# Local layers of a two-part attention kernel: four heads per tile in halves, a longer stream, and the softmax division moved to the output

## The chip, the cores and the metric

The kernel runs on the eight cores of one Trainium2 chip. All cores run the same program, each on its own 256 of 2,048 tokens plus the tokens before them that it needs, and they don't talk to each other. The metric is the device time of the slowest core, in microseconds (us). A core has a matmul engine (TensorE, PE in the profile), three others for vectors (VectorE or DVE, ScalarE or ACT, GpSimd or POOL), and SyncE (SP), whose queue issues the DMAs.

## The reference, cut to what matters

```python
x = L0_attn_x                                   # (1, 2048, 128)
h = layernorm(x) * (1 + ca) + sa
x = x + ga * causal_attention(h)                # 16 heads of 64, full causal: part 1
h = layernorm(x) * (1 + cb) + sb
for i in range(6):                              # DEPTH = 6: part 2, the local layers
    h = local_attn(shift_tokens(h), Wqkv[i], q_scale[i], k_scale[i], Wo[i]) + h
    h = ffn(shift_tokens(h), ...) + h           # layernorm, 128 -> 2 x 341, gelu, -> 128
x = x + gb * h

def local_attn(x, Wqkv, qs, ks, Wo):
    q, k, v = split(x @ Wqkv)                   # 16 heads of 64
    q, k = q / norm(q) * qs, k / norm(k) * ks   # norm over the 64 of a head
    q = q * cos * scale + rotate_half(q) * sin * scale
    k = k * cos / scale + rotate_half(k) * sin / scale
    # windows of 32: a query sees its own 32 keys back; softmax(8 q k) v
    return out @ Wo
```

rotate_half(q) is (-q2, q1) for the two halves q1, q2 of a head's 64 dimensions.

## The kernel before, in words

Part 1 (`causal_attention`) fills the first 526 us and is not touched but for its last DMAs (`load_first`). Part 2 (`windowed_layers`) is the subject. Everything in it is held transposed, features on the 128 partitions and tokens on the columns.

**Phases.** A layer l has two spans of tokens (s = 0, 1) and each span two groups of eight heads (g = 0, 1): 24 phases (l, s, g), numbered p = 0 to 23. A late span is two blocks of 96 queries; an early one is one to three blocks of 66 to 84. A block with one group of heads is an item; there are 50 items j.

**Tiles.** Before the items of a phase, its q and k are made in 8 tiles (`TILES`): tile i holds one pair of heads (64 + 64 partitions), q if i is even and k if odd, for all columns w of the span (w is 66 to 240, and 32 more for k). For each tile PE projects x by the weights (`left`) and by the same weights with each head's halves swapped (`right`, from a second weight array `turned2`), L1203. ACT squares `left` (L1118). PE adds the squares within a head by a matmul with `pairones` (L1210). ACT turns the sum into 1/norm by Ln and Exp (L1126, L1131). DVE multiplies both projections by the head scale and the cos or sin table (L1351, two instructions). POOL adds the two products (L1094). DVE multiplies by 1/norm and writes `qk` (L1360). So 192 tiles in all.

**Items.** For each item: PE makes the scores of eight heads over the mask (L1234, L1239). DVE takes the maximum and subtracts it (L1368, L1372). ACT takes Exp. In the step "divide" DVE sums each row (L1378), takes the reciprocal of the 8 sums per query (L1382), and POOL multiplies the probabilities by it (L1102). PE then transposes them in two halves ("turn", L1248), ACT copies them out (L1163), PE multiplies by the values ("weigh", L1261), and ACT copies the result to `aoT` (L1155).

**Order.** `layers_steps` writes one list of steps by hand, and every engine goes through it in order, with semaphores between the engines. Each item has five places; at each place `fill` lets in some pieces of the tile stream of the next phases and one piece of the feed-forward net. A phase (l, s, 0) may start its tiles only after the step ("down", l-1, s), which ends the layer before for that span; then nearly the whole phase is let in at once, a burst. `SLACK` says how many places ahead of its phase a stream should be done. In this list, for the even phases from 8 to 18, 10 other steps lie between the last rescale of the phase and its scores.

**SP.** It loads the weights of layers 0 and 1 at the start of part 2, then waits for `xa_ready` (the end of layer l-2) and loads those of layer l. It has nothing else to do in part 2.

Of the kernel before, what the change touches and what calls it, by code (L numbers as in the profile page):

```python
# [144 lines left out]
def layer_weights(keep):  # L145

    return (keep["shared_b"][:].rearrange("p (u f) -> p u f", u=2), keep["shared_a"][:].rearrange("p (u f) -> p u f", u=2),
            keep["shared_c"])


def load_qk(sp, io, keep, l):
    wqk, wturn, _ = layer_weights(keep)
    arrived = keep["qk_in"][l % 2]
    sp.dma_start(keep["qkcols"][:, l % 2, :], io["qkcols"][l, :, :]).then_inc(arrived, 16)
    sp.dma_start(wqk[:, l % 2, :], io["Wqkv2"][l, :, 0:2 * INNER]).then_inc(arrived, 16)
    sp.dma_start(wturn[:, l % 2, :], io["turned2"][l, :, :]).then_inc(arrived, 16)


def load_first(sp, io, keep):
    sp.dma_start(keep["edge"][:], io["edge"]).then_inc(keep["tables_in"], 16)  # L160
    sp.dma_start(keep["pairones"][:], io["pairones"]).then_inc(keep["tables_in"], 16)
    for k in range(4):
        sp.dma_start(keep["shared_c"][:, k, :], io["rope2"][k]).then_inc(keep["tables_in"], 16)
    load_qk(sp, io, keep, 0)
# [593 lines left out]
TILES = HEADS_AT_ONCE  # L758
# [12 lines left out]
SLACK = 3  # L771
# [46 lines left out]
def layers_steps():  # L818
# [47 lines left out]
    for j, (p, k) in enumerate(ITEMS2):  # L866
        for place in range(SLOTS):
# [29 lines left out]
def counts_of(kind, *args):  # L897

    return {"project": ["pair"], "gate": ["gate", "pair"], "gelu": ["gelu"], "squares": ["side"], "output": ["output", "side"],
# [29 lines left out]
def windowed_layers(nc, io, keep):  # L929

    with ExitStack() as ctx:
# [17 lines left out]
        wqk, wturn, tables = layer_weights(keep)  # L949
# [6 lines left out]
        qkcols, pairones, edge, qk_in, tables_in = (keep[k] for k in ("qkcols", "pairones", "edge", "qk_in", "tables_in"))  # L956
        maskq = sb("maskq", [BQ, 1 + len(BORDERS), BK])
        maskqb = sb("maskqb", [BQ, 1 + len(BORDERS), 4, BK], BF16)
        identb2 = sb("identb2", [P, P], BF16)
        qk = sb("qk", [P, PHASE_BUFFERS, TILES, SPAN_MAX + WIN])  # L960
        square = sb("square", [P, TILE_BUFFERS, SPAN_MAX + WIN])
        logs = sb("logs", [P, SPAN_MAX + WIN])
        rnorm = sb("rnorm", [P, TILE_BUFFERS, SPAN_MAX + WIN])
        parts = sb("parts", [P, TILE_BUFFERS, 2, SPAN_MAX + WIN])
        rot = sb("rot", [P, TILE_BUFFERS, SPAN_MAX + WIN])
# [61 lines left out]
        def tile_no(p, i):  # L1027
            return TILES * p + i
# [575 lines left out]
```

## Time and profile before

| | |
|---|---|
| median of 3 runs | 1192.53 us (1191.96 to 1202.55) |
| profiled execution, its own time | 1188.36 us |
| its span on the slowest core (core 1) | 1186.6 us; cores 1182.0 to 1186.6 |
| busy, share of the span | PE 975.6 us (82%), DVE 815.6 (69%), ACT 605.1 (51%), POOL 445.3 (38%) |
| part 2 | from about 526 us to the end |
| DMA, mean over the span | 53 GB/s; 31579 packets |

The span is the time from the first to the last instruction of a core; the time of the execution is 1.8 us more. Busy time is the union of an engine's instructions. An instruction's own duration overlaps that of the next one a little, so the pitch of several in a row (the length of a merged row, divided by its count) is the better price of one.

### The profile page before, as it was taken

How to read it: one execution, taken by the hardware profiler on the slowest of the kernel's cores; microseconds unless marked ns; L12 is line 12 of the kernel's file. 1: busy time of each engine (PE TensorE's matmuls, PEld its weight loads, DVE VectorE, ACT ScalarE, POOL GpSimd, SP SyncE). 2: the span in 40 equal slices, each digit the busy share in tenths (PEclk: the TensorE clock that was granted, in tenths of full speed). 3: DMA queues.
4: the chain of work that ended last, by engine and by line, in shares of the span. 5: the costliest groups of instructions: out<-in, count | busy, mean ns of one | idle time of the engine just before them, and what ended most of it. 6: DMA issues, size and time to landing. Idle time of an engine off the chain costs nothing. (4 is left out here: it accounts for less than half of the span.)

```text
span 1186.6 us, 17617 instructions; the slowest of 8 cores (1182.0 to 1186.6 us)
## 1 busy us (share of the span) xinstructions
PE 975.6 (82%) x5604; PEld 651.9 (55%) x5604; DVE 815.6 (69%) x1414; ACT 605.1 (51%) x1272; POOL 445.3 (38%) x454
## 2 busy tenths in 40 slices
PE   6659888988998899977888988888788888886875
PEld 2335445544554455525665866666566666664754
DVE  2756785678567857546786878787877777864672
ACT  3414344434443444435564766657676576564641
POOL 1203663366437635543341433233233232321220
PEclk9969899989998999989998999999999899997885
DMA  6174115311631253214000030003003002100000
GB/s 197 29 162 85 27 40 126 84 27 39 131 71 27 55 119 73 103 52 135 1 2 1 1 120 7 1 1 126 1 2 125 1 2 87 39 2 0 1 1 5
DMA packets 31579, 62.53 MB, mean 53 GB/s; under 512 B 7584, under 2 KB 17022, under 8 KB 27518
## 3 DMA queue, kind: packets, MB, share of 16 engines
q1 hardware_dynamic: 31488, 61.40, 19.9%
q8 instruction: 47, 0.77, 0.3%
q14 instruction: 44, 0.36, 0.1%
HBM read 29.79 MB, written 0.13 MB: 25 GB/s over the span
## 5 line engine op out<-in xcount | busy, mean ns | idle before, releaser
L422 ACT ACTIVATE pt<-ps 128x460 f32<-128x460 f32 (+3 forms) x256 | 129.9, 521 | 215.6 <-PE ps L555 139.4
L348 POOL TENSOR_TENSOR keysum<-pt,keysum 128x460 f32<-128x460 f32 (+3 forms) x148 | 167.4, 1131 | 117.7 <-ACT pt L422 108.1
L1094 POOL TENSOR_TENSOR rot<-parts 128x192 f32<-128x192 f32 (+6 forms) x192 | 113.4, 593 | 244.1 <-DVE qk L1360 123.3
L1351 DVE SCALAR_TENSOR_TENSOR parts<-ps,qkcols,shared_c 128x224 f32<-128x224 f32 (+12 forms) x384 | 140.5, 411 | 90.1 <-ACT square L1118 79.9
L669 DVE TENSOR_REDUCE mpart<-ps 128x1 f32<-128x1024 f32 (+3 forms) x128 | 140.1, 1117 | 86.1 <-PE ps L529 77.5
L1102 POOL TENSOR_TENSOR probs<-probs,rden_l 96x1024 f32<-96x1024 f32 (+4 forms) x50 | 86.8, 1736 | 178.0 <-DVE rden_l L1382 178.0
L1203 PE MATMUL ps<-xa,shared_b 128*128 128x224 f32 (+12 forms) x384 | 107.8, 364 | 38.8 <-DVE parts L1351 19.3
L554 PE MATMUL ps<-qx,kx 128*128 128x460 f32 (+3 forms) x256 | 116.2, 454 | 18.1 <-ACT qm L440 9.9
L573 PE MATMUL ps<-pt,vv 128*64 128x460 f32 (+3 forms) x512 | 112.5, 552 | 0.0
L529 PE MATMUL ps<-kx,qx 128*128 128x512 f32 (+3 forms) x256 | 89.5, 436 | 26.6 <-DMA km<-shared_a 9.6
L1210 PE MATMUL ps<-square,pairones 128*128 128x224 f32 (+12 forms) x384 | 101.2, 347 | 2.6 <-DVEq L1394 1.1
L1203 PE MATMUL ps<-xa,shared_a 128*128 128x224 f32 (+12 forms) x384 | 100.5, 345 | 0.0
L1203 PEld LDWEIGHTS ps<-xa,shared_b 128*128 128x128 f32 x384 | 67.8, 202 | 58.4 <-DVE parts L1351 32.8
L555 PE MATMUL ps<-qm,km 66*128 66x460 f32 (+3 forms) x256 | 93.5, 365 | 0.0
L554 PEld LDWEIGHTS ps<-qx,kx 128*128 128x128 f32 x256 | 50.2, 196 | 78.3 <-issue 55.7
L1131 ACT ACTIVATE rnorm<-logs,lncols 128x192 f32<-128x192 f32 (+6 forms) x192 | 87.2, 454 | 8.9 <-DVE qk L1360 2.9
L1118 ACT ACTIVATE square<-ps 128x192 f32<-128x192 f32 (+6 forms) x192 | 61.4, 320 | 48.8 <-PE ps L1203 47.3
L1360 DVE SCALAR_TENSOR_TENSOR qk<-rnorm,rot 128x192 f32<-128x192 f32 (+6 forms) x192 | 81.5, 446 | 4.4 <-ACT rnorm L1131 3.2
L1126 ACT ACTIVATE logs<-ps,lncols 128x192 f32<-128x192 f32 (+6 forms) x192 | 80.2, 418 | 5.5 <-PE ps L1210 3.4
L1210 PEld LDWEIGHTS ps<-square,pairones 128*128 128x128 f32 x384 | 67.3, 196 | 21.3 <-issue 12.7
L688 DVE TENSOR_TENSOR keysum<-pt,keysum 128x460 f32<-128x460 f32 (+2 forms) x76 | 71.8, 944 | 7.3 <-ACT pt L422 6.4
L529 PEld LDWEIGHTS ps<-kx,qx 128*128 128x128 f32 x256 | 47.2, 202 | 48.5 <-issue 31.8
(148 smaller groups left out, 1761.2 us busy)
## 6 DMA issues: line engine op xcount, KB each, us to landing
kx<-shared_a SPq DMA_DIRECT2D x24, 256.0 KB, 3.0
kx<-shared_b SPq DMA_DIRECT2D x24, 256.0 KB, 3.4
km<-shared_a SPq DMA_DIRECT2D x24, 256.0 KB, 4.0
shared_b<-in_Wqkv SPq DMA_DIRECT2D x6, 1024.0 KB, 7.1
shared_a<-in_turned SPq DMA_DIRECT2D x6, 1024.0 KB, 9.4
qx<-shared_c SPq DMA_DIRECT2D x64, 64.0 KB, 2.8
wv_l<-in_Wqkv SPq DMA_DIRECT2D x6, 512.0 KB, 10.1
wo_l<-in_Wo SPq DMA_DIRECT2D x6, 512.0 KB, 11.3
```

Source lines behind the costliest of these rows:

```text
L348: nc.gpsimd.tensor_tensor(out, new, old, ALU.mult if first else ALU.add).then_inc(summed[False], 1)
L422: nc.scalar.activation(pt[:, (KB * n + kb) % PT_BUFFERS, q], score_bank(x)[:, q], ACT.Exp, scale=DH ** -0.5).then_inc(pt_ready, 1)
L529: mm = nc.tensor.matmul(slot(n)[:, c0 - k0:c1 - k0], qx[u][:, i * P:(i + 1) * P], kx[u][:, c0:c1], start=True, stop=c1 < keys)
L554: nc.tensor.matmul(bank[:, q0:CH], kx[u][:, keys], qx[u][:, q0:CH], start=True, stop=False)
L555: mm = nc.tensor.matmul(bank[:, q0:CH], km[u][:, keys], qm[u][:, q0:CH], start=False, stop=not own)
L573: nc.tensor.matmul(out_bank(h)[DH * half:DH * half + DH, q], vv[:, b, h % GROUP, :], pt[:, (KB * h + b) % PT_BUFFERS, q], start=b < 2, sto ...
L669: nc.vector.tensor_reduce(mpart[:, h % 2, i, k:k + 1], slot(n)[:, 0:k1 - k0], AX.X, ALU.max)\
L1094: nc.gpsimd.tensor_tensor(rot[:, tile_no(p, i) % TILE_BUFFERS, 0:cols], parts[:, t % TILE_BUFFERS, 0, 0:cols], parts[:, t % TILE_BUFFERS, ...
L1131: nc.scalar.activation(rnorm[:, tile_no(p, i) % TILE_BUFFERS, 0:cols], logs[:, 0:cols], ACT.Exp, scale=-0.5, bias=lncols[:, 2:3])\
L1203: mm = nc.tensor.matmul(out(use), w[:, l % 2, f:f + P], xa[l % 2][:, c0:c0 + cols], start=True, stop=True)
L1210: nc.tensor.matmul(side(n["side"])[:, 0:cols], pairones[:], square[:, tile_no(p, i) % TILE_BUFFERS, 0:cols], start=True, stop=True).then_i ...
L1351: ins = nc.vector.scalar_tensor_tensor(out=parts[:, t % TILE_BUFFERS, r, 0:cols], in0=src(use), scalar=qkcols[:, l % 2, k:k + 1], in1=tabl ...
```

## The change

Three edits in part 2.

1. A tile now holds four heads ("quad") with 32 partitions each, and the two halves of the heads side by side: `[128, 2, w]`. q and k of two quads make 4 tiles per phase, 96 in all. Both halves come from projections by the plain weights, so the swapped weights are gone; the turned product reads the other half (`::-1`). The squares of the two halves are added by POOL (`norm2`) and summed per head by a matmul with `headones`. Tables with the head scales multiplied in are made by POOL, 8 per layer, two at the start of each phase and the 8 of layer 0 at the start. As the scores still need a head's 64 dimensions on 64 partitions, the rescaled tile goes to `halfrows`, and SP moves it to `qk` with 8 DMAs per quad.
2. `SLACK` is 5 instead of 3.
3. The step "divide" is gone. In "weigh", PE first sums the transposed probabilities by a matmul with ones, and DVE takes the reciprocal of the sums, now 128 partitions by 4 x queries columns, and multiplies the weighed values by it on the way to `aoT` (in place of ACT's copy).

The weights are loaded by `load_qk` with 4 DMAs per layer in runs of 32 elements.

```diff
 def load_qk(sp, io, keep, l):
-    sp.dma_start(keep["qkcols"][:, l % 2, :], io["qkcols"][l, :, :]).then_inc(arrived, 16)
-    sp.dma_start(wqk[:, l % 2, :], io["Wqkv2"][l, :, 0:2 * INNER]).then_inc(arrived, 16)
-    sp.dma_start(wturn[:, l % 2, :], io["turned2"][l, :, :]).then_inc(arrived, 16)
+    for role in range(2):
+        for f in range(2):
+            split = io["Wqkv2"][l, :, role * INNER:(role + 1) * INNER].rearrange("d (h f e) -> d h f e", h=HEADS, f=2)
+            sp.dma_start(wqk[:, l % 2, 2 * role + f].rearrange("p (h e) -> p h e", h=HEADS), split[:, :, f, :]).then_inc(arrived, 16)
...
-TILES = HEADS_AT_ONCE
+QUADS = HEADS_AT_ONCE // GROUP
+TILES = 2 * QUADS
-SLACK = 3
+SLACK = 5
...
+        if k == 0 and l + 1 < DEPTH:
+            steps += [("tables", l + 1, 2 * (2 * s + g) + f) for f in range(2)]
...
-            elif place == 3:
-                steps.append(("divide", j))
-                if turned < j:
-                    turn(1)
+            elif place == 3 and turned < j:
+                turn(1)
...
 # SP
+            def move(p, d):
+                quad, w = QUADS * p + d, tile_cols(p, 1)[1]
+                sp.wait_ge(rescaled, tile_no(p, 2 * d + 2))
+                if p >= PHASE_BUFFERS:
+                    sp.wait_ge(scores_full, sum(q <= p - PHASE_BUFFERS for q, _ in ITEMS2))
+                for r in range(GROUP):
+                    for f in range(2):
+                        row = DH * (r % 2) + HALF * f
+                        sp.dma_start(qk[row:row + HALF, p % PHASE_BUFFERS, 2 * d + r // 2, :, 0:w],
+                                     halfrows[HALF * r:HALF * r + HALF, quad % 2, :, f, 0:w]).then_inc(moved[quad % 2], 16)
+            load(0)
+            load(1)
+            for n, (kind, *args) in STEPS2:
+                if kind == "rescale" and args[1] % 2:
+                    move(args[0], args[1] // 2)
+                elif kind == "down" and args[1] == 1 and args[0] + 2 < DEPTH:
+                    sp.wait_ge(xa_ready, 1 + 2 * (args[0] + 1))
+                    load(args[0] + 2)
...
 # POOL
+            for m in range(8):
+                make_tables(0, m)
-            for x in (xa[1], xb, gelu, hidden):
+            for x in (xa[1], xb, gelu, hidden, halfrows):
                 ins = nc.gpsimd.memset(x[:], 0.0)
             ins.then_inc(cleared, 1)
...
+                    nc.gpsimd.tensor_tensor(norm2[:, u, 0:cols], square[:, t % 2, 0, 0:cols], square[:, t % 2, 1, 0:cols], ALU.add).then_inc(norm2_ready, 1)
+                    nc.gpsimd.tensor_tensor(rot[:, u, :, 0:cols], parts[:, u, 0, :, 0:cols], parts[:, u, 1, ::-1, 0:cols], ALU.add).then_inc(added, 1)
...
 # PE, scores of the first item of a phase
-                        pe.wait_ge(rescaled, tile_no(p, TILES))
+                        for arrived in moved:
+                            pe.wait_ge(arrived, 16 * MOVE_DMAS * (p + 1))
...
 # PE, weigh
+                    for r in range(2):
+                        mm = nc.tensor.matmul(side(n["side"])[DH * r:DH * r + DH, 0:4 * queries].rearrange("p (c q) -> p c q", c=4), ones64[0:keys, :],
+                                              probsT[0:keys, j % 2, 4 * r:4 * r + 4, 0:queries], start=True, stop=True)
+                    mm.then_inc(side_full, 1)
...
 # DVE
-                    for r, src in ((0, left), (1, right)):
-                        k = 2 * (i % 2) + r
-                        ins = nc.vector.scalar_tensor_tensor(
-                            out=parts[:, t % TILE_BUFFERS, r, 0:cols], in0=src(use), scalar=qkcols[:, l % 2, k:k + 1],
-                            in1=tables[:, k, c0:c0 + cols], op0=ALU.mult, op1=ALU.mult)
+                    for r in range(2):
+                        ins = nc.vector.tensor_tensor(parts[:, t % TILE_BUFFERS, r, :, 0:cols], halves(use),
+                                                      tables[l % 2][:, 2 * (i % 2) + r, :, c0:c0 + cols], ALU.mult)
...
+                    nc.vector.reciprocal(rden[:, 0:4 * queries], side(n["side"])[:, 0:4 * queries]).then_inc(side_free[n["side"] % 2], 1)
+                    v.wait_ge(side_free[n["side"] % 2], n["side"] // 2 + 1)
+                    v.wait_ge(weighed, j + 1 + 3)
+                    nc.vector.tensor_tensor(aoT[:, PHASES[p][2], :, q0:q0 + queries], sum_bank[:, 0:4 * queries].rearrange("p (c q) -> p c q", c=4),
+                                            rden[:, 0:4 * queries].rearrange("p (c q) -> p c q", c=4), ALU.mult).then_inc(aoT_ready, 1)
```

## Rows read from the trace of the kernel before

**Rows 1.** Busy us of PE, PEld, DVE, ACT, POOL by stretch, clock, DMA; sum over 600-1100.
```profile
700.00:800.00 100.00, 86.00 (x660) 67.35 (x659) 81.18 (x164) 64.17 (x150) 34.97 (x41) 0.98 0.11 38
1000.00:1100.00 100.00, 79.29 (x540) 62.74 (x539) 66.56 (x159) 56.37 (x139) 27.65 (x39) 0.88 0.12 38
sum 500.00, PE 418.23 PEld 326.05 DVE 381.30 ACT 314.77 POOL 158.76; mean PE 83.65 PEld 65.21 DVE 76.26 ACT 62.95 POOL 31.75
```
**Rows 2.** Groups of instructions, part 2: count, busy us, mean ns, idle before, releasers.
```profile
L1351 DVE SCALAR_TENSOR_TENSOR parts<-ps,qkcols,shared_c 128x224 f32<-128x224 f32 (+12 forms) x384 | 140.5, 411 | 90.1 <-ACT square L1118 79.9 <-POOL rot L1094 4.4 <-issue 3.6
L1203 PE MATMUL ps<-xa,shared_b 128*128 128x224 f32 (+12 forms) x384 | 107.8, 364 | 38.8 <-DVE parts L1351 19.3 <-DVE xa L1331 9.3 <-DVE xa L1438 5.9
...
L1203 PE MATMUL ps<-xa,shared_a 128*128 128x224 f32 (+12 forms) x384 | 100.5, 345 | 0.0
...
L1360 DVE SCALAR_TENSOR_TENSOR qk<-rnorm,rot 128x192 f32<-128x192 f32 (+6 forms) x192 | 81.5, 446 | 4.4 <-ACT rnorm L1131 3.2 <-POOL rot L1094 1.0 <-DVE xb L1391 0.2
L1126 ACT ACTIVATE logs<-ps,lncols 128x192 f32<-128x192 f32 (+6 forms) x192 | 80.2, 418 | 5.5 <-PE ps L1210 3.4
...
L1378 DVE TENSOR_REDUCE den<-probs 96x8 f32<-96x1024 f32 (+4 forms) x50 | 55.5, 1110 | 2.9
...
L1382 DVE RECIPROCAL rden_l<-den 96x8 f32<-96x8 f32 (+4 forms) x50 | 9.9, 199 | 1.7
```
**Rows 3.** Instructions around the start of phase 10: start, length, operation, count.
```profile
816.74 0.81 DVE L1351 SCALAR_TENSOR_TENSOR parts<-ps,qkcols,shared_c 128x224 f32<-128x224 f32 x2 [0.24 <-ACT square L1118]
...
817.46 1.69 DVE L1360 SCALAR_TENSOR_TENSOR qk<-rnorm,rot 128x192 f32<-128x192 f32 x4
...
823.69 0.74 DVE L1351 SCALAR_TENSOR_TENSOR parts<-ps,qkcols,shared_c 128x192 f32<-128x192 f32 x2 [0.71 <-ACT square L1118]
...
824.20 0.60 PE L1234 MATMUL ps<-maskqb,identb 96*96 96x512 bf16 x2
...
825.93 1.22 DVE L1368 TENSOR_REDUCE negmax<-ps 96x8 f32<-96x1024 f32 x1
```
**Rows 4.** Small DVE instructions of the first 40 us, by form: busy us, mean ns.
```profile
L622 DVE RECIPROCAL ccol<-ccol 128x1 f32<-128x1 f32 x1 | 0.2, 164 | 0.0
...
L623 DVE TENSOR_TENSOR ccol<-ccol 128x1 f32<-128x1 f32 x1 | 0.2, 159 | 0.0
...
L628 DVE TENSOR_TENSOR cols<-modc,ps 128x1 f32<-128x1 f32 x1 | 0.1, 146 | 0.0
```
**Rows 5.** SP's DMAs that fill qx in part 1: issue ns, then us to landing.
```profile
L307 SPq DMA_DIRECT2D qx<-shared_c x16: 507/575/607, 46.3 to 411.2; - x16
...
DMA to landing us min/median/max: 1.9/2.8/4.3
```
**Rows 6.** SP's queue while it loads the weights of layer 3.
```profile
807.06 0.33 SPq L154 DMA_DIRECT2D qkcols<-in_qkcols  x1
...
810.82 4.71 SPq L1061 DMA_DIRECT2D w<-in_W  x1
...
816.55 0.42 SPq L1064 DMA_DIRECT2D ffcols<-in_ffcols  x1
```
**Rows 7.** The start of part 2, in order of time.
```profile
526.21 0.53 POOL L1077 MEMSET xa<- 128x513 f32 x1 [7.88 <-POOLq L169]
...
527.78 0.70 POOL L1077 MEMSET hidden<- 128x720 f32 x1
...
529.22 0.65 DVE L1399 TENSOR_TENSOR center<-x1T,ps 128x480 f32<-128x480 f32 x1 [2.17 <-PE ps L1283]
```
**Rows 8.** Groups of instructions on POOL in part 1, by form.
```profile
L332 POOL TENSOR_TENSOR roped<-parts 128x512 f32<-128x512 f32 x15 | 20.3, 1356 | 69.5 <-DVE parts L650 69.5
```
**Rows 9.** The matmul with ones of part 1: ns min/median/max.
```profile
L579 PE MATMUL ps<-keysum,ones x32: 547/549/654, 113.8 to 519.6; 128*128 128x460 f32 x32
```
**Rows 10.** Groups on DVE in part 2, by form: the centred values of the feed-forward net.
```profile
L1407 DVE TENSOR_TENSOR center<-center,rstd_l 128x192 f32<-128x192 f32 x6 | 6.3, 1054 | 5.5 <-ACT rstd_l L1176 5.5
...
L1417 DVE TENSOR_SCALAR xn<-center,ffcols 128x192 f32<-128x192 f32 x6 | 2.3, 379 | 0.2
```

More of the change, by code:

```diff
@@ L897, in counts_of @@
 def counts_of(kind, *args):
-    return {"project": ["pair"], "gate": ["gate", "pair"], "gelu": ["gelu"], "squares": ["side"], "output": ["output", "side"],
+    return {"project": ["pair"], "gate": ["gate", "pair"], "gelu": ["gelu"], "squares": ["side"], "output": ["output", "side"], "weigh": ["side"],
             "mean": ["side"], "variance": ["side"], "values": ["side"], "normalise": ["ln"], "down": ["down", "side"]}.get(kind, [])
@@ L947, in windowed_layers @@
         xb = sb("xb", [P, XCOLS])
-        wqk, wturn, tables = layer_weights(keep)
+        wqk, raw_tables = layer_weights(keep)
+        tables = [keep["shared_b"][:].rearrange("p (k f c) -> p k f c", k=4, f=2), sb("tables1", [P, 4, 2, CH])]
         wv = sb("wv_l", [P, 2, INNER])
@@ L1145, in _ @@
                         .then_inc(side_free[n["side"] % 2], 1)
-                elif kind == "weigh":
-                    j, = args
-                    p = ITEMS2[j][0]
-                    g = PHASES[p][2]
-                    q0, queries, _ = block_cols(j)
-                    act.wait_ge(weighed, j + 1 + 3)
-                    if p >= 2 and ITEMS2[j][1] == 0:
-                        act.wait_ge(xb_ready, p - 1)
-                    nc.scalar.activation(aoT[:, g, :, q0:q0 + queries],
-                                         sum_bank[:, 0:4 * queries].rearrange("p (c q) -> p c q", c=4), ACT.Copy).then_inc(aoT_ready, 1)
                 elif kind == "turn":
@@ L1199, in _ @@
                     use = n["pair"]
-                    f = (i % 2) * INNER + (4 * g + i // 2) * P
+                    quad = (QUADS * g + i // 2) * P
                     wait_pair_free(pe, use)
-                    for out, w in ((left, wqk), (right, wturn)):
-                        mm = nc.tensor.matmul(out(use), w[:, l % 2, f:f + P], xa[l % 2][:, c0:c0 + cols], start=True, stop=True)
+                    for f in range(2):
+                        mm = nc.tensor.matmul(halves(use)[:, f, :], wqk[:, l % 2, i % 2 * 2 + f, quad:quad + P], xa[l % 2][:, c0:c0 + cols], start=True, stop=True)
                     mm.then_inc(pair_full, 1)
@@ L1207, in _ @@
                     cols = tile_cols(p, i)[1]
-                    pe.wait_ge(squared, tile_no(p, i) + 1)
+                    pe.wait_ge(norm2_ready, tile_no(p, i) + 1)
                     wait_free(pe, side_free, n["side"])
-                    nc.tensor.matmul(side(n["side"])[:, 0:cols], pairones[:], square[:, tile_no(p, i) % TILE_BUFFERS, 0:cols], start=True, stop=True).then_inc(side_full, 1)
+                    nc.tensor.matmul(side(n["side"])[:, 0:cols], headones[:], norm2[:, tile_no(p, i) % TILE_BUFFERS, 0:cols], start=True, stop=True).then_inc(side_full, 1)
                 elif kind == "values":
@@ L1316, in _ @@
             nc.vector.memset(means[:], 1.0 / DIM)
+            nc.vector.memset(ones64[:], 1.0)
+            nc.vector.memset(headones[:], 0.0).then_inc(ones_cleared, 1)
+            v.wait_ge(ones_cleared, 1)
+            for r in range(GROUP):
+                nc.vector.memset(headones[HALF * r:HALF * r + HALF, HALF * r:HALF * r + HALF], 1.0)
             nc.vector.memset(lncols[:, 0:1], EPS)
```

122 lines of the change are left out of this document (70 added, 52 removed).

## The prediction

> **What bounds the kernel now.** I read the busy time by stretch first [rows 1]. Over the 500 us from 600 to 1100, PE is busy for 418 and DVE for 381 us, ACT for 315, POOL for 159. PE and DVE are both near their limit, and neither is there alone. Then the groups of part 2 [rows 2]: the largest idle time on DVE, 90.1 us, stands before the products `parts`, and 79.9 of it ends with ACT's square, which waits for PE's projection. So DVE carries the work, and the latency of PE to ACT to DVE at each tile adds the gaps. Last the timeline at the start of a phase [rows 3]: within a burst of tiles DVE goes from one instruction to the next. A DVE microsecond saved is therefore worth nearly one; a PE or ACT microsecond is worth the gap that it shortens. DMA is nearly idle here (a share of 0.11 to 0.12 [rows 1]).
>
> **Price of a DVE column.** Two `parts` of 192 columns take 0.74 us and two of 224 take 0.81 [rows 3]: 0.07 us for 64 columns, 1.09 ns each, which leaves 0.16 us fixed per instruction.
>
> **Tiles on DVE.** 384 products become 192 of twice the width, and 192 rescales become 96 [rows 2]: the columns stay, 192 + 96 = 288 fixed parts go, 288 x 0.16 = **-46 us**. Bounds: nothing gained if the two-plane operands cost extra, 0; by the fixed part of the smallest instruction, 0.146 us [rows 4], -42. I take -46, from instructions of the same kind.
>
> **Division on DVE.** Gone: the row sums, 55.5 us, and 50 small reciprocals, 9.9 [rows 2], so -65. New: one product per item, 4 x queries columns (24 items of 384, 10 of 272, 6 of 320, 6 of 264, 4 of 336: 16,784 columns): 50 x 0.16 + 16,784 x 0.00109 = +26. New too: 50 reciprocals over as many columns. A reciprocal of one column takes 164 ns, one of eight 199 [rows 2, 4]. That is 35 ns for seven columns, 5 ns each, where a product costs 1.09. So 50 x 0.164 + 16,784 x 0.005 = **+92**. Bounds: at a product's rate it would be 26. If the fixed part were that of the smallest instruction, 146 ns [rows 4], a column would cost (199 - 146) / 7 = 7.6 ns, and the sum 135. The two rows of the same operation speak for 5; I keep both ends. The division sums to -65 + 26 + 92 = **+53**, and DVE's work with the tiles to **+7 us**: what the wide tiles save, the reciprocal eats.
>
> The Trainium skill, "VectorE: DVE Perf Modes" (section "Walkthrough: the 8-slice pipeline in each mode"), says that a reciprocal runs as an iterative divide with a repeat count of 8. At its 0.96 GHz eight steps would be an estimated 8.3 ns per column, 148 us for the 50, and the sum 56 us worse. The rows above, one column against eight, show less than eight steps, but more than one.
>
> **PE, ACT, POOL.** PE loses half of 107.8 + 100.5 [rows 2] and half of the squares' matmuls, which have the instruction count and the widths of one of these two, so about -155 us by busy time. It gains sums by ones: a 460-column pair of instructions is 1.1 us [rows 9], two such of 336 columns per item, side by side or in turn, 0.8 to 1.6 us, so 40 to 80. ACT loses half of Ln (80.2 [rows 2]) and of the like Exp, and its copy moves to DVE; over 100 us. Neither is the bound. What they give is a part of the 90.1 us: 192 tiles of 0.47 us each become 96, which at the same wait saves 45. POOL's new sum stands between square and matmul, so I take **-40**, between 0 (each wait doubles with the tile) and -75.
>
> POOL loses the 1.7 us division, and with it a collision: `center` (192 columns, DVE, both inputs in SBUF) takes 1054 ns where its neighbour takes 379 [rows 10]. Some of this comes back through wider POOL additions. I take **-8** (0 to -20).
>
> **Moves.** The scores wait no longer for the rescale, but for SP. A DMA of 32 rows costs SP 0.575 us to issue and lands 2.8 us after its issue [rows 5]. Eight per quad are 4.6 us. The last two tiles of a burst come out some 3.5 us apart, about two DVE tiles of 1.8 us (two products and a rescale of 384 to 448 columns at the price above). So the second quad waits 1.1 to 1.3 us for the first on SP's queue, and lands at 1.3 + 7 x 0.575 + 2.8 = 8.1 us after the last rescale. Mask and scores add 1.7 (824.20 to 825.93 [rows 3]): **9.9 us** from the last rescale to the maximum. Before it is 825.93 - 819.15 = 6.8, of which DVE works some 5.5. Which steps fill it is in the step list. For phases 4, 8, 10, 12, 14, 16, 18 and 22 the list now has 0 to 4 steps between last rescale and scores, though the stream is asked to be five places early: these phases may not start before the layer below is done, and slack can't change that. In the new list DVE has an output (0.9 us) and the products of two tiles (2.4) there, 3.3 us. So it idles 6.6 where it idled 1.2: +5.4. In five of these phases (4, 8, 12, 16, 22) that is **+27 us**.
>
> In the other three (10, 14, 18) the load of two layers on is issued right before, at the same "down". SP is held from 807.06 to 816.97, 4.71 us in one DMA [rows 6], while the burst runs. The last rescale will come about 8.7 us after the first product (four tiles of 1.8 and 1.5 of latency), at about 817.3. Both quads are then issued from 817.0 on, 9.2 us, and land 11.2 after the rescale: 8.4 instead of 5.4. The load itself changes: 2 MB in long rows become 1 MB in 8,192 pieces of 128 bytes, which no row prices; between 0 and 10 us more of SP's queue, I take 4. Three times 12.4 is **+37 us**.
> The Trainium skill, "DMA: Bandwidth & Descriptors" (Specifications), gives 512 bytes as the least transfer for line rate, with a read-modify-write below it; no row here shows that.
>
> In odd phases an item's scores lie between, and the moves are covered; in phase 20 a whole burst does. If that cover goes, the price is the same 5.4. What is queued behind the scores on PE while it waits: values, the next tiles' sums, weigh.
>
> **Start.** DVE waits for `cleared` before anything. Now POOL is done with it at 528.5, and DVE begins at 529.22 [rows 7]. New ahead of it: 8 tables of 512 columns, each between a fill of 513 (0.53 us [rows 7]) and an addition of 512 (1.36 [rows 8]); I take 0.8, nearer to the fill since one input is read, 6.4 us, and a fill of 2,176 columns, 2.1. So 529.2 becomes about 537: **+8** (+6 to +13). Phase 0 has the moves uncovered too: **+8**, and the loads of layers 0 and 1 ahead of them on SP.
>
> **Chain at 1081 to 1113.** Here the feed-forward net and the burst of phase 22 stand alone. The burst falls from 12 to 9 us, part of which is counted; the division in its way goes: **-5**.
>
> **Sum.** +7 - 8 - 40 + 27 + 37 + 8 + 8 - 5 = **+34 us**. The profiled execution took 1188.4, so 1222; the median of the runs lies 4 us above it, so **1226 us**. Its own range is 1200 to 1250.
>
> **Rivals.**
> *Faster: a cheap reciprocal.* Place: the 50 reciprocals. At 1.09 ns per column the sum falls by 66 to -32: **1160**. It decides at 34 / 16.8 = 2.0 ns below my price, at about 3 ns: cheaper than that, the change gains. For it: DVE is as near to its limit as said. Against it: the 35 ns between one and eight columns. Chance 0.17.
> *Faster: the moves are hidden.* If PE's lead or lighter work lets the quads arrive in time, 27 + 37 + 8 go: **1154**. For it: PE has some 100 us less to do. Against it: the wait is on DVE's own rescale, and PE gains nothing by being early. Chance 0.11.
> *Nothing changes: the gaps shrink more.* If the lighter PE removes 75 us of the 90, the sum is -1: **1191**. Chance 0.12.
> *Slower: reciprocals near eight steps.* By the upper row, 7.6 ns, +43: **1269**, and up to 20 more if the small pieces hold SP. The skill's rule of the repeat count lies here. Chance 0.18.
> *The change doesn't do what it says.* The longer stream is one such: it moves odd phases only. It is in my forecast.
> The forecast itself has 0.42.
>
> **Numbers.** About 1% is what a measurement of this kernel can tell from no change. Faster by over 1%: 0.17 + 0.11 = 0.28. Within 1%: 0.12. Slower: 0.42 + 0.18 = 0.60. The range of 8 in 10 goes from 1150, which takes in most of both faster cases, to 1285, which leaves out the worst of the upper case.
>
> **What would show it.** In the profile after: reciprocals of 384 columns at about 2.1 us (0.58 if cheap, 3.1 if dear); products of 384 columns at 0.58; idle on DVE or PE before the mask matmul, ended by the DMA into `qk`, 5 to 10 us in each even phase from 4 on, longest in 10, 14 and 18; the first `center` at 537; idle before `parts` at half. I am wrong if the reciprocal costs like a product, or if the maxima of even phases start within 7 us of the last rescale.

## The result, and the profile after

The changed kernel takes **1379.4 us** (median of 4 runs, 1375.6 to 1391.1) beside 1192.5 us for the kernel before: a ratio of 1.155, interval 1.144 to 1.167, so 16% slower. All times here and below are medians of those executions in which no half of the chip ran slower at a lower clock. The prediction was 1226 us, its range 1150 to 1285. The sign was foreseen; the size, +187 us instead of +34, was not, and it lies far outside the range.

The page of the kernel after gives the whole in a few lines: busy time and share of the span by engine, then the granted TensorE clock in 40 slices.

```profile
span 1373.8 us, 16248 instructions; the slowest of 8 cores (1352.2 to 1373.8 us)
PE 1006.8 (73%) x5228; PEld 640.5 (47%) x5228; DVE 816.3 (59%) x1132; ACT 505.2 (37%) x934; POOL 439.7 (32%) x453
PEclk9969999999999996688777888778776777776765
```

DVE is busy for 816.3 us, and before it was 815.6. The span grew by 187 us all the same, so the whole loss is idle time of the engine that the prediction had called nearly the bound. The clock row falls from 9s to 6s, 7s and 8s exactly where part 2 begins (slice 16 of 40). Before it stood at 8 and 9 there, but for the last slices:

```profile
PEclk9969899989998999989998999999999899997885
```

The windows of the kernel after show the same by stretch (columns as in [rows 1], which hold the answers of before):

```profile
700.00:800.00 100.00, 75.76 (x554) 53.95 (x552) 68.69 (x96) 41.63 (x77) 21.35 (x25) 0.85 0.25 55
1000.00:1100.00 100.00, 63.39 (x372) 47.28 (x371) 53.06 (x84) 35.84 (x67) 26.29 (x34) 0.73 0.23 52
sum 500.00, PE 342.94 PEld 245.81 DVE 298.40 ACT 182.14 POOL 117.45; mean PE 68.59 PEld 49.16 DVE 59.68 ACT 36.43 POOL 23.49
```

In the same 500 us DVE works for 298 us where it worked for 381, PE for 343 where it worked for 418. Nothing took the place of DVE as the bound. The engines wait for one another.

Where they wait is in the groups of the kernel after, part 2: count, busy us, mean ns, idle before, releasers ([rows 2] has the groups of before).

```profile
L1427 DVE RECIPROCAL maskq<-ps 128x384 f32<-128x384 f32 (+4 forms) x50 | 112.4, 2249 | 14.8 <-PE ps L1295 14.8
L1406 DVE SCALAR_TENSOR_TENSOR halfrows<-rnorm,rot 128x384 f32<-128x384 f32 (+6 forms) x96 | 60.8, 671 | 29.5 <-ACT rnorm L1177 26.6 <-DMA qk<-halfrows 2.4 <-DVE xb L1377 0.5
L1415 DVE TENSOR_REDUCE negmax<-ps 96x8 f32<-96x1024 f32 (+4 forms) x50 | 55.9, 1118 | 107.5 <-PE ps L1275 107.2
L1395 DVE TENSOR_TENSOR parts<-ps,shared_b 128x384 f32<-128x384 f32 (+7 forms) x96 | 50.7, 573 | 48.2 <-ACT square L1164 46.4 <-PE ps L1238 1.8
L1395 DVE TENSOR_TENSOR parts<-ps,tables 128x384 f32<-128x384 f32 (+7 forms) x96 | 46.4, 526 | 41.9 <-ACT square L1164 38.1 <-POOL rot L1144 3.0 <-PE ps L1238 0.5
L1433 DVE TENSOR_TENSOR aoT_l<-ps,maskq 128x384 f32<-128x384 f32 (+4 forms) x50 | 25.4, 508 | 1.7
...
L1443 DVE TENSOR_TENSOR xb<-ps,xb 64x192 f32<-64x192 f32 (+6 forms) x24 | 8.1, 338 | 29.2 <-PE ps L1314 29.0
L1245 PE MATMUL ps<-norm,headones 128*128 128x192 f32 (+6 forms) x192 | 67.6, 441 | 68.0 <-POOL norm L1142 51.1 <-DVE maskq L1427 14.7 <-DMA qk<-halfrows 1.8
L1314 PE MATMUL ps<-aoT_l,wo_l 128*128 128x192 f32 (+6 forms) x192 | 54.2, 449 | 36.6 <-DVE aoT_l L1433 36.6
L1270 PE MATMUL ps<-maskqb,identb 96*96 96x512 bf16 (+4 forms) x100 | 38.7, 479 | 76.3 <-issue 66.5 <-DMA qk<-halfrows 9.8
L1253 PE MATMUL ps<-wv_l,xa 128*128 128x512 f32 (+4 forms) x100 | 81.4, 908 | 0.0
```

The groups of before for the maximum, the sum after the output, the mask and the values have no row ahead of the prediction; the same view of the kernel before reads:

```profile
L1368 DVE TENSOR_REDUCE negmax<-ps 96x8 f32<-96x1024 f32 (+4 forms) x50 | 55.6, 1112 | 8.1 <-PE ps L1239 8.0
L1391 DVE TENSOR_TENSOR xb<-ps,xb 64x192 f32<-64x192 f32 (+6 forms) x24 | 8.1, 336 | 18.0 <-PE ps L1273 17.7
L1234 PE MATMUL ps<-maskqb,identb 96*96 96x512 bf16 (+4 forms) x100 | 30.5, 388 | 4.1 <-DVE qk L1360 4.1
L1218 PE MATMUL ps<-wv_l,xa 128*128 128x512 f32 (+4 forms) x100 | 61.4, 698 | 0.0
```

Three waits are to be read here. Before the maximum DVE idles 107.5 us instead of 8.1: scores wait for moved rows. Before the output PE idles 36.6 us for DVE's division of `aoT`. Before the sum of squares PE idles 68.0 us, 51.1 of it for POOL's new addition. And one thing that did not happen: the idle time before `parts`, 48.2 + 41.9 = 90.1 us, is what it was, 90.1 [rows 2], although there are half as many tiles.

PE did not get lighter either. It has fewer instructions, 5228 for 5604, but its busy time rose from 975.6 to 1006.8 us: with the lower clock the same matmuls take longer, the values 908 ns for 698 and the mask 479 for 388.

The timeline of the kernel after at the start of phase 12 (start, length, operation, count, idle before) shows the first wait in one place:

```profile
952.11 10.07 SPq L1092 DMA_DIRECT2D qk<-halfrows  x16
...
954.03 0.51 DVE L1406 SCALAR_TENSOR_TENSOR halfrows<-rnorm,rot 128x336 f32<-128x336 f32 x1 [1.25 <-ACT rnorm L1177]
...
963.61 0.85 PE L1270 MATMUL ps<-maskqb,identb 68*68 68x400 bf16 x2 [6.23 <-issue]
964.39 1.60 PE L1275 MATMUL ps<-qk 64*68 64x100 f32 x16
...
966.04 0.99 DVE L1415 TENSOR_REDUCE negmax<-ps 68x8 f32<-68x800 f32 x1 [7.05 <-PE ps L1275]
```

SP issues sixteen moves in 10.07 us, 0.63 us each. The last rescale ends at 954.54 and the maximum starts at 966.04, 11.5 us later, with DVE idle for the last 7.05. In the windows of the kernel after around that stall (columns as above) PE does nothing from 958 to 962, and then gets half its clock. It had a low clock, 0.58, in the 4 us before the stall too, although it was busy for 3.38 of them:

```profile
954.00:958.00 4.00, 3.38 (x15) 2.86 (x13) 2.01 (x5) 1.34 (x3) 0.71 (x2) 0.58 0.30 73
958.00:962.00 4.00, 0.00 (x0) 0.00 (x0) 0.92 (x2) 0.00 (x0) 3.24 (x5) 0.85 0.27 66
962.00:966.00 4.00, 2.39 (x19) 1.57 (x19) 0.00 (x0) 0.00 (x0) 0.00 (x0) 0.50 0.09 22
```

A granted clock of 0.50 is the level of 1.2 GHz.

### The profile page after: what moved, and what is told of

It is laid out like the page before. It is cut to its first block and busy times, and to the rows that moved or that the text cites. A ratio compares the mean times of both kernels' runs of the same rounds, so it can differ in the third digit from the quotient of the medians.

```text
span 1373.8 us, 16248 instructions; the slowest of 8 cores (1352.2 to 1373.8 us)
## 1 busy us (share of the span) xinstructions
PE 1006.8 (73%) x5228; PEld 640.5 (47%) x5228; DVE 816.3 (59%) x1132; ACT 505.2 (37%) x934; POOL 439.7 (32%) x453
## 5 line engine op out<-in xcount | busy, mean ns | idle before, releaser
L1142 POOL TENSOR_TENSOR norm<-square 128x192 f32<-128x192 f32 (+6 forms) x96 | 60.9, 634 | 558.1 <-ACT square L1164 504.4
L1238 PE MATMUL ps<-xa,shared_a 128*128 128x224 f32 (+12 forms) x384 | 108.6, 431 | 36.6 <-DVE xa L1377 18.4
L1427 DVE RECIPROCAL maskq<-ps 128x384 f32<-128x384 f32 (+4 forms) x50 | 112.4, 2249 | 14.8 <-PE ps L1295 14.8
L1415 DVE TENSOR_REDUCE negmax<-ps 96x8 f32<-96x1024 f32 (+4 forms) x50 | 55.9, 1118 | 107.5 <-PE ps L1275 107.2
L1245 PE MATMUL ps<-norm,headones 128*128 128x192 f32 (+6 forms) x192 | 67.6, 441 | 68.0 <-POOL norm L1142 51.1
L1238 PEld LDWEIGHTS ps<-xa,shared_a 128*128 128x128 f32 x384 | 88.9, 263 | 48.9 <-DVE xa L1377 19.4
L1144 POOL TENSOR_TENSOR rot<-parts 128x384 f32<-128x384 f32 (+6 forms) x96 | 100.1, 1043 | 27.2 <-DVE parts L1395 26.0
L1198 ACT ACTIVATE probsT<-ps 128x384 f32<-128x384 f32 (+4 forms) x100 | 44.4, 444 | 110.9 <-PE ps L1284 110.7
L1253 PE MATMUL ps<-wv_l,xa 128*128 128x512 f32 (+4 forms) x100 | 81.4, 908 | 0.0
L1314 PE MATMUL ps<-aoT_l,wo_l 128*128 128x192 f32 (+6 forms) x192 | 54.2, 449 | 36.6 <-DVE aoT_l L1433 36.6
L1395 DVE TENSOR_TENSOR parts<-ps,shared_b 128x384 f32<-128x384 f32 (+7 forms) x96 | 50.7, 573 | 48.2 <-ACT square L1164 46.4
```

The source lines that it names most:

```text
L1144: nc.gpsimd.tensor_tensor(rot[:, u, :, 0:cols], parts[:, u, 0, :, 0:cols], parts[:, u, 1, ::-1, 0:cols], ALU.add).then_inc(added, 1)
L1238: mm = nc.tensor.matmul(halves(use)[:, f, :], wqk[:, l % 2, i % 2 * 2 + f, quad:quad + P], xa[l % 2][:, c0:c0 + cols], start=True, stop=True)
L1245: nc.tensor.matmul(side(n["side"])[:, 0:cols], headones[:], norm2[:, tile_no(p, i) % TILE_BUFFERS, 0:cols], start=True, stop=True).then_in ...
L1253: nc.tensor.matmul(side(n["side"])[0:keys, :], xa[l % 2][:, c0:c0 + keys], wv[:, l % 2, g * CH:(g + 1) * CH], start=True, stop=True)\
L1427: nc.vector.reciprocal(rden[:, 0:4 * queries], side(n["side"])[:, 0:4 * queries]).then_inc(side_free[n["side"] % 2], 1)
```

## The experiments

The first theory, A, was that the reciprocal and the moves both cost, by the waits that they cause and the reciprocal by its work too. The rivals: one of them does it all, or the longer stream, or the clock. Four kernels undo or keep one part each. Changes in us are read against the changed kernel's 1379.4 or against the kernel before, measured again beside each group of kernels: 1191.5 to 1193.0 us.

### One part alone: denominators, or tiles

The kernel before with the new denominators and nothing else (the edit cut, and its second half in words):

```diff
-                steps.append(("divide", j))
+    v: reciprocal(rden, sum by ones on the side bank); aoT = sum_bank * rden
```

> The kernel before with the third edit alone: sums by a ones matmul in weigh, reciprocal of 4 x queries columns and product on VectorE, no divide step. Theory A (reciprocal on the critical engine): VectorE gets 112 + 25 - 65 = 72 us more work and it is the busiest engine beside TensorE, and the output step now waits for the reciprocal, so about 1265 to 1290 us against 1197. Theory B (the loss comes from the tiles and their moves): the reciprocal falls into idle time, about 1200 us.

Measured: 1291.3 us, ratio 1.081 (1.075 to 1.086), **+99 us**, just above A's range. The groups of this kernel:

```profile
L1364 DVE RECIPROCAL maskq<-ps 128x384 f32<-128x384 f32 (+4 forms) x50 | 112.4, 2248 | 7.3 <-PE ps L1237 7.1
...
L1256 PE MATMUL ps<-aoT_l,wo_l 128*128 128x192 f32 (+6 forms) x192 | 48.6, 411 | 34.6 <-DVE aoT_l L1370 34.6
```

DVE's work for the denominators rises by 112.4 + 25.4 - 65.4 = 72 us, but the work beside it got shorter where POOL's long division is gone: the rescales by 13 us (81.5 [rows 2], here 68.0), the normalised `center` by 13 (17.3 us, here 4.7) and the product into `hidden` by 5 (14.0, here 8.5). DVE's busy time therefore rises by 42 us only, from 815.6 to 857.2, and about 57 of the 99 us are not work. The largest of the new waits is at the reciprocal's place: weigh, reciprocal, product, output follow one another, and PE waits 34.6 us at the output.

The change without the new denominators (the old row sums, small reciprocals and POOL's division stay), the edit in words:

```diff
-    tiles, moves, tables, SLACK 5, denominators by ones
+    tiles, moves, tables, SLACK 5
```

> The changed kernel with the third edit undone: tiles of four heads in halves, moves by SyncE, longer stream, but row sums, small reciprocal and POOL's multiplication as before. Theory A: the tiles save some 80 us of VectorE work and gaps and the moves cost some 80 to 100, so 1200 to 1230 us. Theory B: most of the loss is in here, 1300 us or more.

Measured: 1291.1 us, ratio 1.081 (1.075 to 1.086), **+99 us** too. That is above A's range and below B's: the tiles save less of the moves' price than either had it. The two parts give 99 + 99 = 198, and the whole change costs 187. It splits into halves.

### One suspect out of the whole change: moves, or reciprocal

```diff
-                if kind == "rescale" and args[1] % 2:
-                    move(args[0], args[1] // 2)
...
-                    nc.vector.scalar_tensor_tensor(out=halfrows[:, quad % 2, i % 2, :, 0:cols],
+                    nc.vector.scalar_tensor_tensor(out=qk[:, p % PHASE_BUFFERS, 2 * (i // 2):2 * (i // 2) + 2, i % 2, 0:cols],
```

> The changed kernel without the moves: the rescale writes straight into qk and the scores wait for the rescale. It leaves out the regrouping of the rows, so it multiplies other rows than the reference. Theory A (each even phase waits some 6 to 10 us for the moves, and nothing else does): 70 to 90 us less than the changed kernel, about 1295 to 1305. Theory B (a wait moves elsewhere, to TensorE's clock or the reciprocals): less than 40 us gained.

Measured: 1288.6 us, ratio 1.080 (1.076 to 1.084), **91 us below** the changed kernel. DVE's idle time before the maximum falls from 107.5 to 29.8, by 78, which is most of the 91; 75 of the 78 stand before the first maxima of the twelve even phases (84.9 us in sum, here 9.7), and under 2 before those of the odd ones:

```profile
L1410 DVE TENSOR_REDUCE negmax<-ps 96x8 f32<-96x1024 f32 (+4 forms) x50 | 55.8, 1116 | 29.8 <-PE ps L1272 29.6
```

Then the reciprocal replaced by an ordinary DVE operation over as many columns:

```diff
-                    nc.vector.reciprocal(rden[:, 0:4 * queries], side(n["side"])[:, 0:4 * queries])
+                    nc.vector.tensor_scalar(rden[:, 0:4 * queries], side(n["side"])[:, 0:4 * queries], 0.0, 0.0625, ALU.mult, ALU.add)
```

> The changed kernel with each reciprocal replaced by an ordinary instruction of the same shape that writes a constant, so the division is by a constant. Theory A: 50 instructions fall from 2.25 us to about 0.52 us, 86 us of VectorE, and each stands in the way of weigh and output, so 85 to 110 us less, about 1270 to 1295. Theory B (reciprocals hide behind TensorE): less than 40 us gained.

Measured: 1282.9 us, ratio 1.076 (1.070 to 1.081), **97 us below**. DVE's busy time falls from 816.3 to 732.2, by 84. So the time that the reciprocal takes beyond an ordinary operation is worth slightly more than its own length, in a kernel whose DVE is idle for four tenths of the span: no reading of the busy share would have shown that. It is worth more than undoing the denominators as a whole (88 us, 1379.4 to 1291.1).

### What do the tiles save by themselves?

The change without moves and with the old denominators, both edits from above together.

> The changed kernel with the old division and without the moves (it leaves out the regrouping of the rows): the tiles of four heads, the POOL sum of squares and the longer stream alone. Theory A (the costs add up: 97 for the tiles edit, 91 of them the moves): 1195 to 1210 us. Theory B (tiles alone save the 46 us of instruction overhead and 40 us of gaps that the prediction gave them): 1110 to 1140 us.

Measured: 1190.2 us beside 1191.5, ratio 0.9996 (0.998 to 1.001), a little below A's range and far above B's. The tiles, with the longer stream, save **nothing**, though DVE has 815.6 - 774.5 = 41 us less to do. The groups of this kernel say where it went:

```profile
L1266 PE MATMUL ps<-norm,headones 128*128 128x192 f32 (+6 forms) x192 | 69.3, 451 | 68.1 <-POOL norm L1144 67.8
L1144 POOL TENSOR_TENSOR norm<-square 128x192 f32<-128x192 f32 (+6 forms) x96 | 61.3, 638 | 125.2 <-ACT square L1174 90.1 <-DVE qk L1418 35.1
```

and its timeline shows one such place:

```profile
815.35 2.02 DVE L1418 SCALAR_TENSOR_TENSOR qk<-rnorm,rot 128x384 f32<-128x384 f32 x3
816.04 0.92 POOL L1144 TENSOR_TENSOR norm<-square 128x224 f32<-128x224 f32 x1 [1.47 <-DVE qk L1418]
817.01 1.12 PE L1266 MATMUL ps<-norm,headones 128*128 128x224 f32 x2 [2.75 <-POOL norm L1144]
```

The sum of a head's two halves is a new link: square on ACT, addition on POOL, sum of squares on PE. POOL itself waits here until DVE's rescale frees a buffer (1.47 us), adds for 0.92, and PE stands still for 2.75. The test is to let PE add:

```diff
-                    nc.gpsimd.tensor_tensor(norm2[:, u, 0:cols], square[:, t % 2, 0, 0:cols], square[:, t % 2, 1, 0:cols], ALU.add)
...
-                    nc.tensor.matmul(side(n["side"])[:, 0:cols], headones[:], norm2[...], start=True, stop=True)
+                    for f in range(2):
+                        mm = nc.tensor.matmul(side(n["side"])[:, 0:cols], headones[:], square[:, tile_no(p, i) % 2, f, 0:cols], start=f == 0, stop=f == 1)
```

> The changed tiles with the old denominators and without the moves (the rescale writes straight into qk, so the rows are not regrouped: that part of the computation is left out), and now the sum of the two squares is made by TensorE, as two accumulating matmuls, instead of by an addition on POOL. The same kernel with POOL's addition took 1190 us, although its VectorE had less to do than in the kernel before. Theory P: POOL's addition of about 1.4 us stands between ScalarE's square and TensorE's sum in the chain of each tile (68 us of TensorE's idle time there ended on it), and also slows VectorE's centering beside it; without it the tiles save what they were made for: 1150 to 1175 us. Rival Q: the room is set by TensorE's lower granted clock, by the order of the steps or by the two pair banks, and the wait only changes its name: 1183 to 1195 us.

Measured: **1143.7 us**, ratio 0.957 (0.954 to 0.961), 46 us below the same kernel with POOL's addition and below P's range. DVE's busy time is the same in both, 774.2 and 774.5 us, so a collision of POOL with DVE isn't what went; the link in the chain is. The group that answers to the one above:

```profile
L1263 PE MATMUL ps<-square,headones 128*128 128x224 f32 (+12 forms) x384 | 89.9, 363 | 2.0 <-DVEq L1451 1.4 <-ACT square L1170 0.2
```

PE has 384 instructions for 192 there and still gains: 20.6 us more work against 66 us less idle time.

### What in the moves costs

Four transfers of 64 rows for eight of 32, the same bytes:

```diff
-                    for f in range(2):
-                        sp.dma_start(qk[row:row + HALF, ..., 2 * d + r // 2, :, 0:w], halfrows[HALF * r:HALF * r + HALF, quad % 2, :, f, 0:w])
+                    sp.dma_start(qk[row:row + DH, ..., 2 * d + r // 2, :, 0:w], halfrows[from_row:from_row + DH, quad % 2, :, r % 2, 0:w])
```

> The changed kernel with four transfers of 64 rows in place of each eight of 32 rows: the same number of rows and bytes leaves for qk, with half as many issues on SP (the rows land in the wrong places: the regrouping is left out in this sense). Theory S (SP's serial issue of 0.6 us for each transfer is what the moves cost: two quads of 5 us each after the last rescale): the gap in even phases falls by about 4 us and in odd ones by some 3, 24 phases: 35 to 70 us below the changed kernel, so 1310 to 1345 us. Rival L (landing and packets, that is the bytes on the DMA queues, set it): less than 15 us below, 1365 to 1380 us.

Measured: 1322.7 us, **57 us below** the changed kernel, ratio 1.109 (1.105 to 1.112). The group and the line of the DMA issues (KB each, us to landing) of this kernel:

```profile
L1415 DVE TENSOR_REDUCE negmax<-ps 96x8 f32<-96x1024 f32 (+4 forms) x50 | 55.8, 1117 | 61.7 <-PE ps L1275 61.6
...
qk<-halfrows SPq DMA_DIRECT2D x96, 112.0 KB, 2.3
```

Each of these transfers holds SP as long as one of 32 rows did (a median of 0.593 us, before 0.586) and lands no sooner (2.3 us, before 2.0), and still 57 of the 91 us are gone: SP's serial issue is the larger part of the moves' price. The Trainium skill, "SBUF — State Buffer" (section "The DMA setup-cost knee"), puts a roughly fixed 2 us on every transfer, mostly completion. The landing of 2.0 us agrees with it; it is paid once per quad, since landings overlap, while the issues add up.

Next, whether the stream asked to be five places early matters:

```diff
-SLACK = 5
+SLACK = 3
```

> The changed kernel with SLACK at 3 again. Theory A (an earlier stream gives the moves their time, and that is all): equal within 10 us or up to 20 slower. Theory C (tiles were the work that filled the gaps of the feed-forward chain, and an early stream takes it away from there): 10 to 40 us faster than the changed kernel.

Measured: 1379.7 us, ratio 1.158 (1.155 to 1.161): no difference. The other way round, the kernel before with the longer stream alone (`SLACK = 5`):

> The kernel before with SLACK at 5 alone. Theory A: within 5 us of before, as no move needs the lead. Theory C (filler leaves the feed-forward chain): 5 to 20 us slower.

Measured: 1197.1 us, ratio 1.0045 (1.003 to 1.006), 6 us slower than the 1191.5 beside it. The stream's length is worth 6 us at most.

### The clock

Six idle matmuls of 512 columns ahead of the wait for moved rows keep PE busy through a part of the stall:

```diff
+                        if p >= 4 and p % 2 == 0:
+                            pe.wait_ge(lowered, j)
+                            for _ in range(6):
+                                nc.tensor.matmul(score_banks[:, 0, :], means[:], xa[PHASES[p][0] % 2][:, 0:CH], start=True, stop=True)
```

> The changed kernel with six matmuls of 512 columns that nobody reads, put into the score banks ahead of TensorE's wait for the moved rows, in the phases 4, 6, ... 22: TensorE is busy through part of the stall of some 6 us and the work behind is untouched. Theory K (the lower granted clock after each stall is a notable part of the 186 us: a matmul after it runs at half speed): 15 to 40 us below the changed kernel, so 1340 to 1365 us, with a higher granted clock. Rival W (the stall itself is the price, the clock only goes with it): within 8 us of the changed kernel, 1372 to 1388 us, or above it.

Measured: 1369.7 us, ratio 1.149 (1.1435 to 1.1545), 10 us below the changed kernel, whose own interval (1.144 to 1.167) covers it. The clock rose (rows of the slowest core of the changed kernel, then of this one):

```profile
core 1: 1373.8 us, clock 0.822
```

```profile
core 4: 1367.9 us, clock 0.848
```

So the gain is not clear of the noise, and K's 15 to 40 us did not come. But the test is a weak one. It covers ten phases of 24, it won back about a quarter of the clock that the change had lost (from 0.83 to 0.857 in the median of the cores; the kernel before has 0.928), and DVE's idle time before the maxima grew a little under it, from 107.5 to 112.8 us. Where stalls were filled no large gain came; whether the lower clock carries a part of the loss is not shown.

### The reciprocal on another engine

The kernel before with the new denominators, the reciprocal made by ScalarE as Exp(-Ln(x)):

```diff
-                    nc.vector.reciprocal(rden[:, 0:4 * queries], side(...))
+                    nc.scalar.activation(rden[:, 0:4 * queries], side(...), ACT.Ln)
+                    nc.scalar.activation(rden[:, 0:4 * queries], rden[:, 0:4 * queries], ACT.Exp, scale=-1.0)
```

> The kernel before with the third edit, but the reciprocal made by ScalarE as Exp of minus Ln of the sum; VectorE has only the product. If the price and the engine of the reciprocal are what the third edit costs, VectorE has 65 - 25 = 40 us less work than before and ScalarE 28 us more (50 x (0.5 + 0.5) - 22), so 1150 to 1195 us. If the sums in weigh and the later division cost by their place in the chain, 1200 to 1240.

Measured: **1173.8 us**, ratio 0.985 (0.983 to 0.987): 1.5% faster than the kernel before, and 117 us faster than the same with DVE's reciprocal.

### Do the repairs add up in the whole change?

The whole change with both repairs, PE's sum and ScalarE's reciprocal:

> The whole change, its regrouping included, with two repairs: TensorE sums the two squares by two accumulating matmuls (POOL's addition goes), and the reciprocal is made by ScalarE as Exp(-Ln(x)) instead of by VectorE. If the three causes are separate terms that add up (reciprocal in the chain, POOL's sum in the chain, moves), the time is that of the tiles without moves and with TensorE's sum (1144 us), less some 19 for ScalarE's reciprocal, plus 91 for the moves: 1205 to 1230 us, still above the kernel before. Rival: the moves hide better once the engines are less late (the stall at the phase ends was also waiting for VectorE): below 1190 us. Other rival: the moves' stall hides what the repairs save (they share the same time): above 1250 us.

Measured: 1280.5 us, ratio 1.073 (1.069 to 1.078). Neither 1205 to 1230 nor below 1190: the rival "above 1250" holds. The groups of this kernel show where the time goes:

```profile
L1421 DVE TENSOR_REDUCE negmax<-ps 96x8 f32<-96x1024 f32 (+4 forms) x50 | 55.8, 1116 | 146.6 <-PE ps L1281 146.6
...
L1276 PE MATMUL ps<-maskqb,identb 96*96 96x512 bf16 (+4 forms) x100 | 35.4, 443 | 131.4 <-issue 118.1 <-DMA qk<-halfrows 13.3
```

DVE now waits 146.6 us before the maxima. Before the first maxima of the even phases it is 103 us, in the change 85, and before those of the odd phases 36, in the change 12: there the moves had been covered, and with the other links shortened they no longer are. The kernel without moves, with PE's sum and the old denominators, took 1143.7, and 1280.5 is 137 above it. So the price of the moves rises from 91 to some 137 us, an estimate, as the kernel with both repairs and no moves was not run (were ScalarE's reciprocal worth its 18 us there too, it would be 155). The repairs took 99 us off the change; which of the two lost by the moves is open.

The same kernel with the odd halves issued by ScalarE's queue:

```diff
+                if kind == "rescale" and args[1] % 2:
+                    act.wait_ge(rescaled, tile_no(p, 2 * d + 2))
...
+                        nc.scalar.dma_start(qk[row:row + HALF, ..., 2 * d + r // 2, :, 0:w], halfrows[HALF * r:HALF * r + HALF, quad % 2, :, 1, 0:w])
```

> The kernel with both repairs, and the moves of the odd halves issued by ScalarE on its own queue instead of by SP: four issues of 0.6 us on each of two engines in place of eight on one, with every row put where it belongs. If SP's serial issue is the price of the moves (rival to the number of rows and packets on the DMA engines), a quad takes 2.5 us to issue instead of 5 and 35 to 60 us go: 1150 to 1185 us. If it is the packets, or if ScalarE's 192 issues of 0.6 us (115 us on an engine that is busy for 505) and its waits for the rescale cost as much as they give: 1195 to 1230 us, within 12 us of the kernel with both repairs.

Measured: 1314.6 us, ratio 1.102 (1.098 to 1.105), 34 us slower than on one queue, against all expectations, the rival's included. The groups of this kernel:

```profile
L1422 DVE SCALAR_TENSOR_TENSOR halfrows<-rnorm,rot 128x384 f32<-128x384 f32 (+6 forms) x96 | 67.1, 735 | 65.5 <-ACT rnorm L1182 64.7 <-DVE xb L1392 0.6
L1431 DVE TENSOR_REDUCE negmax<-ps 96x8 f32<-96x1024 f32 (+4 forms) x50 | 55.8, 1116 | 57.6 <-PE ps L1290 57.6
```

Its timeline in phase 12:

```profile
927.27 2.17 ACTq L1162 DMA_DIRECT2D qk<-halfrows  x3
929.54 0.40 ACT L1177 ACTIVATE logs<-ps,lncols 128x168 f32<-128x168 f32 x1 [4.13 <-issue]
...
930.44 0.51 DVE L1422 SCALAR_TENSOR_TENSOR halfrows<-rnorm,rot 128x336 f32<-128x336 f32 x1 [2.79 <-ACT rnorm L1182]
```

The wait before the maxima falls as foreseen, from 146.6 to 57.6. But ScalarE, which issues now, is late with the norm of the next tile: DVE waits 64.7 us for `rnorm`, 2.79 of them in the place shown, and ACT had done nothing for 4.13 us. For 2.81 of them its queue was held by the four issues of a quad, and for some 1.2 ahead of them by the wait for the quad's rescale. On a queue that has work behind it neither is free.

## Why the prediction was wrong

**The step that a DVE microsecond saved is worth one** failed, and with it two terms that were added up from DVE's work. The sum was made of work on DVE with a few gaps added. DVE's work came out as forecast (+7 said, +0.7 measured), and the 187 us are all idle time of DVE: 99 more before the maxima, 25 before the rescales, 22 before `xb`, 17 before the normalised `center`, and the rest elsewhere. Kernel by kernel, from the one before to the changed one: tiles without moves -1 us (said: -86), the new denominators on top of them +98 (said: +53), the moves on top of both +91 (said: +72). The terms one by one:

- *Tiles, -46, bounds 0 to -46.* As work nearly right: 41 us less in the kernel without moves and with the old denominators. As time nothing: POOL's new sum of squares, which the prediction named and gave no price of its own, stands in the chain of each tile, and PE waited 68 us for it. Only once PE did the sum were tiles and gaps together worth 49 us (1143.7 beside 1193.0), where 46 + 40 stood.
- *Gaps before `parts`, -40, bounds 0 to -75.* The likeliest value was wrong and the lower bound right: 90.1 us before and after, half as many waits of twice the length.
- *PE lighter by 155 us of busy time, less 40 to 80 for the sums.* It became 31 us busier. The fall of the clock was in none of the terms.
- *Reciprocals, +92, bounds 26 to 135.* They measured 112.4 us, 2.55 us for 384 columns and 1.80 for 264: 6.25 ns per column and 0.15 us fixed. The low fixed part of [rows 4], 146 ns, was nearer than 164, and the price from it, 7.6, was too high, as 53 ns over seven columns is coarse. The term was mis-sized by 20 us. What the step missed is that the reciprocal was costed as work alone: with its place in the chain from weigh to output, and with the side bank held for 2.55 us, in which PE's sum of squares waits (14.7 us), the denominators cost 99 us where 53 stood. The Trainium skill, "VectorE: DVE Perf Modes" ("Walkthrough: the 8-slice pipeline in each mode"), with its repeat count of 8 gave an estimated 8.3 ns per column; the trace shows 6.25, between that and the 5 of the prediction.
- *Product, +26.* Measured 25.4, 0.56 us for 384 columns. Sums by ones, 40 to 80: 44.2.
- *Moves, +27 + 37 + 8 = 72.* From last rescale to maximum 9.9 us were said for even phases; measured are 10.2 to 11.8 in the phases 0, 4, 8, 12, 16, 20 and 22, and 17.0, 14.6 and 13.4 in the phases 10, 14 and 18, where 12.9 was said, or 16.9 with the load. In phase 0 it is 8.5 us more than before (10.2 for 1.7), where 8 was said. An issue takes 0.63 us and the landing 2.0. DVE's idle time before the first maxima of the even phases grew by 80 us, and odd phases were covered in this kernel, as said. There DVE does idle about 7.5 us between rescale and maximum, where it idled 1.9, but the kernel without moves has 7.9 in the same places. The mechanism was right here, and the size, 91 us, a fifth too low.
- *POOL and DVE, -8.* `center` with `rstd_l` fell from 1335 to 365 ns, 13 instructions, -12.6 us; the product into `hidden` gave 5.5, and the rescales 8 (68.7 us in the kernel with the old division, 60.8 here). As work that is 26, more than said. As time it is not visible: DVE's idle time before the same `center` rose by 17 us.
- *Start, +8.* Measured: the first `center` waits 7.99 us for POOL's last fill, where it waited 2.17, so about +6. It began at 529.8 and not at 537, since POOL began its part 2 some 6 us earlier in this execution.

```profile
520.14 5.36 POOL L1117 TENSOR_SCALAR shared_b<-shared_c,qkcols 128x512 f32<-128x512 f32 x8 [7.72 <-POOLq L172]
...
529.77 0.65 DVE L1451 TENSOR_TENSOR center<-x1T,ps 128x480 f32<-128x480 f32 x1 [7.99 <-POOL halfrows L1124]
```

(the timeline of the kernel after, start of part 2; [rows 7] are the same places before).

So the 187 us are 98 for the denominators (on the kernel before 99: 72 more work, 31 given back, 57 of waits), 91 for the moves as the rest then stood, and nothing for tiles whose saving went into POOL's link. **Of the rivals** the dear reciprocal (1269) was nearest, and none held two terms wrong at once. What stays open: how the price of uncovered moves divides between issue and landing with every row in its place, which repair loses its worth beside them, and how much of each part is the lower clock that comes with it.

## What to carry to other kernels

Where two engines are both some 80% busy and feed one another tile by tile, price a new operation by its place first: who waits for its result, and which buffer or bank it holds meanwhile. Here its length counted in full in the chain, and 41 us of work saved beside it counted for nothing. Before moving rows between partitions by DMA, count the issues on the one queue (here 16 x 0.63 us per phase) and ask what is left to do for the engines in that time; larger transfers helped, a second queue with work behind it didn't. Costs that share a stall don't simply add: the moves were worth 91 us in the changed kernel and some 137 in the repaired one.

## What the runs showed of the hardware

A reciprocal on DVE takes 6.25 ns per column of 128 lanes and 0.15 us fixed (2552 ns for 384 columns, 1802 for 264), against 558 ns for a product of 384. On ScalarE, Ln and Exp over the same columns take 449 and 483 ns on average in the kernel with both repairs (groups on ACT):

```profile
L1195 ACT ACTIVATE maskq<-maskq 128x384 f32<-128x384 f32 (+4 forms) x50 | 24.1, 483 | 1.6
L1193 ACT ACTIVATE maskq<-ps 128x384 f32<-128x384 f32 (+4 forms) x50 | 22.5, 449 | 14.2 <-PE ps L1301 12.7 <-DVE aoT_l L1436 0.7
```

Two activations, 46.6 us in all, do what 112.4 us of DVE did.
